# Context columns loaded for five of eight chunks, and the decayed sum moved in time

### What is the reference?

```python
energy = jnp.einsum('bcn,bmn->bcm', x1, x2)          # x1 = layernorm(x), x2 = context
attn = jax.nn.softmax(energy, axis=-1)
attn = attn / (RENORM_EPS + attn.sum(axis=1, keepdims=True))
x_r = jnp.einsum('bcm,bmn->bcn', attn, x1_2)         # x1_2 = context
t = x1 - (jnp.einsum('oc,bcn->bon', conv_w, x_r) + conv_b[None, :, None])
...
K = jax.nn.sigmoid(decay)
def scan_fn(s, xt):
    s = K * s + xt                                   # over the context, from zero
    return (s, s)
```

### What does the change do?

- For chunk 1 (tiles 4 to 7) the odd sample is loaded by columns too, from a new input `ctxO` that the host lays out. Its four T steps (j = 4 to 7) fall away. Five of a pair's eight column chunks are loaded now, each 1 MB, in four buffers instead of three; 8 MB more are loaded in all.
- The loads are in another order: for pair 0 first what the energies need, with rows for sums and O behind the loads of pair 1. Each load waits only for the chunk that it overwrites.
- The decayed sum of a pair runs up to one pair later, and a part of it stands behind the softmax's small steps.
- The making of the decay weights is moved behind the first pairs' normalisation.
- In the tail, "N" (next columns) and its ScalarE copy come ahead of the exponentials; S leaves the tail's front, to the places in `ROWS_OUT`.

```diff
-    cT = sb("cT", [P, 3, KC, 512])
+    cT = sb("cT", [P, 4, KC, 512])
...
+    TS = [0, 1, 2, 3, 8, 9, 10, 11, 12]
+    NT = len(TS)
+    PLACE = {(0, 0): 0, (1, 0): 1, (1, 1): 2, (2, 0): 3, (3, 0): 4}
...
+    BEFORE = {1: [(0, 0), (0, 1), (0, 2)], 2: [(1, 0), (1, 1), (1, 2)], 3: [(2, 0), (2, 1), (2, 2), (2, 3)],
+              4: [(3, 1), (3, 2), (3, 3)], 5: [(4, 1), (4, 2), (4, 3), (5, 0)], 6: [(5, 2), (5, 3), (6, 0), (6, 1)],
+              7: [(7, 0), (7, 1), (7, 2)]}
+    BEHIND = {1: [(0, 3)], 2: [(1, 3)], 3: [(3, 0)], 4: [(4, 0)], 5: [(5, 1)], 6: [(6, 2), (6, 3)], 7: [(7, 3)]}
+    ROWS_OUT = {(1, 15): 0, (2, 15): 1, (3, 12): 2, (4, 9): 3, (5, 8): 4, (6, 6): 5, (7, 1): 6}
...
                 yield ("E", p, j)
-                if j + LEAD < STEPS:
+                if j + LEAD in TS:
                     yield ("T", p, j + LEAD)
                 if p >= 1 and j >= 4:
                     yield ("O", p - 1, j - 4)
+                if p == 0 and j in (1, 5):
+                    yield ("W", 0, j // 5)
+                if (p, j) in ROWS_OUT:
+                    yield ("S", ROWS_OUT[p, j], 0)
             for j in range(LEAD + 1):
                 if p >= 1:
                     yield ("O", p - 1, 9 + j)
                 if j == 0:
-                    yield ("S", p, 0)
                     if p + 1 < NP:
                         yield ("N", p + 1, 0)
+                    yield ("X", p, 0)
                 elif p + 1 < NP:
                     yield ("T", p + 1, j - 1)
+                if (p, STEPS + j) in ROWS_OUT:
+                    yield ("S", ROWS_OUT[p, STEPS + j], 0)
             yield ("A", p, 0)
...
             def rows(b, c):
+                p = b // 2
+                if p >= 2:
+                    sp.wait_ge(s_o, 4 * (p - 2) + c + 1)
+                    sp.wait_ge(s_acc, 4 * (p - 2) + c + 1)
...
+            def columns(b, c):
+                p, h = b // 2, b % 2
+                q = piece(p, c, h)
+                if q >= 4:
+                    old = next(k for k, v in PLACE.items() if v == (q - 4) % 5)
+                    sp.wait_ge(s_en, 4 * ((q - 4) // 5) + old[0] + 1)
...
             sp.dma_start(g.X[:, 0:FIRST, :], xv[:, 0:FIRST, :]).then_inc(s_x[0], 16)
             rows(1, 0)
             columns(0, 0)
+            columns(0, 1)
+            columns(1, 1)
+            rows(1, 2)
+            columns(0, 2)
+            rows(1, 3)
+            sp.dma_start(g.X[:, FIRST:NP, :], xv[:, FIRST:NP, :]).then_inc(s_x[1], 16)
+            columns(0, 3)
...
+            rows(3, 0)
+            columns(2, 0)
             rows(0, 0)
...
+            columns(2, 1)
+            columns(3, 1)
+            rows(0, 1)
+            rows(1, 1)
+            rows(3, 2)
+            columns(2, 2)
+            rows(3, 3)
+            rows(0, 2)
+            rows(0, 3)
+            rows(2, 0)
+            columns(2, 3)
+            for b, c in ((3, 1), (2, 1), (2, 2), (2, 3)):
+                rows(b, c)
+            for p in range(2, NP):
+                a, b = 2 * p, 2 * p + 1
+                rows(b, 0)
+                columns(a, 0)
+                columns(a, 1)
+                rows(a, 0)
+                columns(b, 1)
+                rows(a, 1)
+                rows(b, 2)
+                columns(a, 2)
+                rows(b, 3)
+                rows(b, 1)
+                rows(a, 2)
+                rows(a, 3)
+                columns(a, 3)
...
             for p in range(NP):
+                if p == 0:
+                    part_max(0, 0)
+                    decay_columns()
+                    part_max(0, 1)
+                    normal(1, range(FIRST, NP))
+                else:
+                    take_a2(p - 1)
+                    if p == 1:
+                        inverse(1, range(FIRST, NP))
+                        normalise(FIRST)
+                    for n, (pair, chunk) in enumerate(BEFORE[p]):
+                        weighted_sum(pair, chunk)
+                        if n in (1, 2):
+                            part_max(p, n - 1)
+                part_max(p, 2)
+                soft_max(p)
                 if p >= 1:
-                    take_a2(p - 1)
-                for c in range(4):
-                    weighted_sum(p, c)
-                    if c < 3:
-                        part_max(p, c)
-                soft_max(p)
-                if p + FIRST < NP:
-                    normalise(p + FIRST)
-                if p >= 1:
+                    if p + FIRST < NP:
+                        normalise(p + FIRST)
+                    for pair, chunk in BEHIND[p]:
+                        weighted_sum(pair, chunk)
                     dve.wait_ge(s_xnt, p)
                     take_out(p - 1)
```

More of the change, by code:

```diff
@@ L335, in phase_a @@
     s_t, s_tc = sem("ctT_psum"), sem("ctT")
-    s_cT = [sem(f"cT{i}") for i in range(3)]
+    s_cT = [sem(f"cT{i}") for i in range(4)]
     s_en, s_mx, s_exp, s_cws, s_a2p, s_a2 = (sem(n) for n in ("energy", "max", "exp", "cws", "a2_psum", "a2"))
@@ L345, in cols, with piece @@
         return 512 if c < 3 else ML
+    TS = [0, 1, 2, 3, 8, 9, 10, 11, 12]
+    NT = len(TS)
+    PLACE = {(0, 0): 0, (1, 0): 1, (1, 1): 2, (2, 0): 3, (3, 0): 4}
+    def piece(p, c, h):
+        return 5 * p + PLACE[c, h]
+    BEFORE = {1: [(0, 0), (0, 1), (0, 2)], 2: [(1, 0), (1, 1), (1, 2)], 3: [(2, 0), (2, 1), (2, 2), (2, 3)],
[3 more added lines that the diff above has]
+    ROWS_OUT = {(1, 15): 0, (2, 15): 1, (3, 12): 2, (4, 9): 3, (5, 8): 4, (6, 6): 5, (7, 1): 6}
     def pe_order():
@@ L370, in pe_order @@
             yield ("O", NP - 1, i)
+            if i == 6:
+                yield ("S", NP - 1, 0)
     with nc.Block() as block:
@@ L383, in rows @@
                     sp.dma_start(ctx[0:ML, b % 4, MF, :], w["ctx"][b, MF * P:M, :]).then_inc(s_ctx[b % 4][3], 16)
[L385 to L398, removed]
+            def columns(b, c):
[4 more added lines that the diff above has]
+                    sp.wait_ge(s_en, 4 * ((q - 4) // 5) + old[0] + 1)
+                src = w["ctxT"][p].rearrange("k n m -> n k m")[:, :, 512 * c:512 * c + cols(c)] if h == 0 else \
+                    w["ctxO"][p].rearrange("k n m -> n k m")
+                sp.dma_start(cT[:, q % 4, :, 0:cols(c)], src).then_inc(s_cT[q % 4], 16)
             sp.dma_start(g.X[:, 0:FIRST, :], xv[:, 0:FIRST, :]).then_inc(s_x[0], 16)
@@ L402, in _ @@
             columns(0, 0)
-            rows(0, 0)
-            sp.dma_start(g.X[:, FIRST:NP, :], xv[:, FIRST:NP, :]).then_inc(s_x[1], 16)
-            for p in range(NP):
-                if p >= 1:
[L407 to L422, removed]
+            columns(0, 1)
@@ new lines, in _ @@
+            columns(1, 1)
[4 more added lines that the diff above has]
+            columns(0, 3)
+            sp.wait_ge(s_pch, 1)
+            for h in range(2):
+                sp.dma_start(cw[h * T:(h + 1) * T, h * T:(h + 1) * T], w["conv_wT"]).then_inc(s_cw, 16)
+            for n, src in enumerate((w["conv_b"], w["bn_gamma"], w["bn_beta"])):
+                for h in range(2):
+                    sp.dma_start(vec[h * T:(h + 1) * T, n:n + 1], src.rearrange("(c o) -> c o", o=1)).then_inc(s_cw, 16)
@@ L447, in _ @@
             ch.link(nc.vector.reciprocal(kk[:, 0:1], kk[:, 1:2]))
[L448 to L454, removed]
             def normal(q, pairs):
@@ L468, in normal, with inverse @@
                 nc.vector.tensor_scalar(sd[:, lot], mv[:, lot, 1], LN_EPS, None, ALU.add).then_inc(s_stat, 1)
+            def inverse(q, pairs):
+                lot = slice(pairs[0], pairs[-1] + 1)
                 dve.wait_ge(s_sd, q + 1)
@@ L476, in _, with decay_columns @@
             normal(0, range(FIRST))
+            inverse(0, range(FIRST))
             for p in range(FIRST):
                 normalise(p)
+            dve.wait_ge(s_wz, 1)
+            dve.wait_ge(s_used, 2)
+            nc.vector.tensor_tensor_scan(wrow[:, T - 1:], bc(kk[:, 0:1], P, M), bc(g.ones[:, 0:1], P, M), 0.0,
+                                         ALU.mult, ALU.add).then_inc(s_wr, 1)
+            nc.vector.memset(wk[:, 0, 0:1], 0.0)
+            nc.vector.tensor_copy(wk[:, 0, 1:MF], bc(kk[:, 0:1], P, MF - 1))
+            nc.vector.memset(wk[:, 1, 1:MF], 1.0)
+            dve.wait_ge(s_wr, 1)
+            nc.vector.tensor_reduce(g.wtot[:], wrow[:, T - 1:], AX.X, ALU.add).then_inc(s_wt, 1)
             dve.wait_ge(s_wp, 1)
             nc.vector.tensor_copy(wrev[:, 0:2], out[:, 0:2]).then_inc(s_wc, 1)
[L482 to L489, removed]
+            def decay_columns():
+                dve.wait_ge(s_wf, 1)
+                nc.vector.tensor_copy(wcol[:, MF:MT], out[:, 17:18]).then_inc(s_wc, 1)
+                nc.vector.tensor_copy(wk[:, 1, 0:1], out[:, 16:17]).then_inc(s_wc, 1)
+                dve.wait_ge(s_wc, 3)
+                ch.link(nc.vector.tensor_tensor_scan(wcol[:, MF - 1::-1], wk[:, 0, :], wk[:, 1, :], 0.0,
+                                                     ALU.mult, ALU.add))
```

(83 more changed lines are left out.)

### What did one profiled run look like?

One profiled execution on the slowest core, in us unless ns is written; L12 is line 12 of the kernel. 1 busy time (PEld: TensorE's weight loads), 2 busy tenths in 40 slices (PEclk: granted clock), 3 DMA queues, 4 the chain that ended last, 5 costly groups with the idle time before them and its releaser, 6 DMA issues. The chain is left out here.

```text
span 1132.4 us, 12781 instructions
## 1 busy us (share of the span) xinstructions
PE 949.9 (84%) x4623; PEld 478.2 (42%) x4623; DVE 656.0 (58%) x1235; ACT 408.9 (36%) x716; POOL 108.1 (10%) x131
## 2 busy tenths in 40 slices
PE   4799999999947799999985877537998769999994
PEld 2334443444414455555531333224454336444443
DVE  6677656766644244355326798848899746222225
ACT  2322222222222657555434877423343331111110
POOL 2000000000020000000001002550000000233320
PEclk8899999999978899999976998768999879999997
DMA  9956886678007011200002000044000034222226
GB/s 348 378 192 233 319 311 225 234 275 342 7 1 297 1 75 65 85 1 1 1 1 68 1 1 1 0 163 210 1 1 1 1 121 180 74 94 92 87 74 232
DMA packets 39503, 135.59 MB, mean 120 GB/s; under 512 B 8545, under 2 KB 8673, under 8 KB 30482
## 3 DMA queue, kind: packets, MB, share of 16 engines
q1 hardware_dynamic: 35618, 122.72, 28.4%
q0 software_dynamic: 3680, 12.06, 3.2%
q10 hardware_dynamic: 144, 0.00, 0.0%
HBM read 124.55 MB, written 10.23 MB: 119 GB/s over the span
## 5 line engine op out<-in xcount | busy, mean ns | idle before, releaser
L504 DVE SCALAR_TENSOR_TENSOR a_acc<-a_ctx,a_wcol,a_acc 128x1024 f32<-128x1024 f32 x96 | 123.3, 1284 | 3.4
L633 ACT ACTIVATE a_ctT<-a_ring 128x512 f32<-128x512 f32 (+1 forms) x104 | 60.4, 582 | 152.9 <-PE a_ring L681 140.5
L721 PE MATMUL a_out<-a_ctx,a_a 128*64 128x512 f32 (+1 forms) x416 | 108.0, 615 | 2.7 <-DVE a_a L542 2.7
L706 PE MATMUL a_en<-a_cT,a_xnT 128*64 128x512 f32 (+1 forms) x256 | 106.8, 516 | 0.7 <-issue 0.7
L706 PE MATMUL a_en<-a_ctT,a_xnT 128*64 128x512 f32 (+1 forms) x256 | 106.9, 516 | 0.0
L2195 PE MATMUL f_a<-exp_all,exp_raw 128*128 x184 | 86.5, 594 | 1.7 <-ACT exp_raw L2111 1.7
L893 DVE TENSOR_REDUCE b_nmax<-b_sc 128x1 f32<-128x512 f32 x64 | 41.2, 685 | 66.1 <-PE b_sc L1068 66.1
L681 PEld LDWEIGHTS a_ring<-ident,a_ctx 128*128 128x128 f32 x384 | 42.4, 146 | 84.8 <-issue 44.1
L681 PE MATMUL a_ring<-ident,a_ctx 128*128 128x128 f32 x384 | 65.3, 296 | 9.2 <-DMA a_ctx<-in_ctx 8.1
L967 ACT ACTIVATE b_wts<-b_sc,b_nmax 128x512 f32<-128x512 f32 x64 | 43.6, 692 | 20.4 <-DVE b_nmax L893 20.4
L1078 PE MATMUL b_ring<-ident,b_wts 128*128 128x128 f32 x256 | 37.6, 287 | 13.7 <-ACT b_wts L967 13.6
(11 more groups left out here) (385 smaller groups left out, 1758.3 us busy)
## 6 DMA issues: line engine op xcount, KB each, us to landing
a_ctx<-in_ctx SPq DMA_DIRECT2D x48, 1024.0 KB, 7.2
a_cT<-in_ctxT SPq DMA_DIRECT2D x24, 1024.0 KB, 9.7
exp_all<-in_mr SPq DMA_DIRECT2D x8, 1536.0 KB, 16.6
b_tern_raw<-in_f SPq DMA_DIRECT2D x4, 2048.0 KB, 7.5
exp_all<-yrows SPq DMA_DIRECT2D x8, 512.0 KB, 8.1
a_ctx<-in_ctx SPq DMA_DIRECT2D x16, 130.0 KB
xrows<-exp_raw SPq DMA_DIRECT2D x8, 256.0 KB, 2.0
out<-X SPq DMA_DIRECT2D x8, 256.0 KB, 2.4
```

The lines of the kernel that those rows point to most:

```text
L504: ins = nc.vector.scalar_tensor_tensor(acc[rows], src, wcol[rows, i:i + 1], acc[rows], ALU.mult, ALU.add)
L633: nc.scalar.activation(ctT[:, n % 4, 0:m], ring[n % 2][:, 0:m], ACT.Copy).then_inc(s_tc, 1)
L706: last = nc.tensor.matmul(en[h * T:(h + 1) * T, 512 * c:512 * c + cols(c)], xnT[:, k, h * T:(h + 1) * T], rhs, start=(k == 0), stop=(k == ...
L721: last = nc.tensor.matmul(out[h * T:(h + 1) * T, :], a2[0:rows, p % 2, i, h * T:(h + 1) * T], ctx[0:rows, (2 * p + h) % 4, i, :], start=(i ...
```

### How fast was the old version?

| what | us |
|---|---|
| median of three runs (1129.36 to 1132.67) | 1130.16 |
| the profiled execution: its own time; its span | 1134.12; 1132.4 |
| PE busy in the span | 949.9 |
| PE busy in the stretch 56.27 to 320.00 (263.73 long) | 261.02 |
| DVE busy in the same stretch | 172.67 |
| share of DMA time used in it; rate | 0.62; 230 GB/s |
| the same in 25 to 60 us | 1.01; 375 GB/s |
| decayed sum on DVE, 96 multiply-adds of 1284 ns | 123.3 |
| 384 transposes of 128x128 on PE, busy | 65.3 |
| first energies of pair 1 start; those four pairs later | 56.27; 203.44 |

### What happened to the run time?

About level: a run takes 0.37% more time than it did.

The changed kernel takes 1135.47 us (median of eight runs, 1133.99 to 1139.04) against 1131.89 us for the kernel before (eight runs): a ratio of 1.0037, 95% interval 1.0022 to 1.0052. It is 3.6 us slower. The profiled execution took 1137.68 us.

What follows compares the result with a forecast made beforehand. PE was taken to bound the phase, loads only its first 50 us. Gains of 18 and 14.6 us make 33; less 5 of waits and perhaps 2 of clock leaves 26: 1104 us, 1094 to 1120 in 8 of 10 cases.

Steps and rivals of the forecast that it cites:

- The price of a T step: On PE, a step with T takes 2.45 us, without 1.72; each of 32 dropped saves 0.73 us, 23.4 in all.
- The early start: At the phase's start, pair 0 needs seven 1 MB pieces and no sum, so pair 1 could start near 36, not 56.27.
- That the sum fits only just into 4.62 us of idle VectorE: In the tail, the sum's part behind the softmax, 4.6 to 6.4 us, goes into DVE's 4.62 us idle before `take_out`.
- The step that failed: In pairs 4 to 6, PE waits 1 to 2.3 us each for the scaled attention, 5 us in all.
- The clock: After PE's waits in pairs 4 to 6, a lower granted clock costs perhaps 2 us.
- By pair 2 the gain: At chunk 2 of pair 2's energies, start near 91 instead of 109.3: 18 us gained by then.
- The forecast bound: Loads bind early: rows for pair 2's second T group come after 29.75 MB and land near 84 us.
- the forecast's sum without waits: Over the phase, 18 us by pair 2 plus 14.6 in pairs 3 to 7, in all 33 us gained.
- The side that was named for a slower end: Loads late through several pairs, DVE behind in pairs 5 and 6, waits lower the clock: 1136 us; slower given 0.04.

### Why was the prediction wrong?

The forecast was 1104 us, 26 us faster; the kernel came out 3.6 us slower.

**The main cause.** Each pair ends in a tail, in which the softmax of the pair is made. In the tails of pairs 3 to 6 two moves of the change stand in series on one chain: maximum, exponentials, small steps, decayed sum, reading of the attention output, scaled attention, next energies on PE. The exponentials stand behind the copy of the next pair's columns on ScalarE and start 2.0 to 3.9 us late; the sum's part behind the softmax adds 5.5 us or more on VectorE. PE waits 4.12, 4.12, 4.66 and 4.63 us, 17.5 in all, and then works for four microseconds or more at half clock. With the exponentials alone put back ahead of the copy the kernel took 1113.6 us instead of 1135.5, and the waits fell to 7.2 us in all. With that part of the sum alone cut to 8 columns it took 1114.1 us; with both 1109.1 us. So the order on ScalarE, with the sum behind it, turned a gain of 19 us (1132.8 to 1113.6) into a loss.

**What was right.** The price of a T step (the four transposes that were dropped 32 times): 0.73 us forecast; steps are 2.45 us with it and 1.71 us without after the change, and a pair without a wait takes 34.0 us instead of 36.8. The early start: pair 1 begins at 39.6 us instead of 56.3; the forecast was near 36 (it counted seven loads of 1 MB for pair 0; the last one that pair 0 needs ends at 8.25 MB). That the sum fits only just into 4.62 us of idle VectorE, and that pairs 4 to 6 would wait for it: the place was right.

**The step that failed.** "In pairs 4 to 6 PE should wait 1 to 2.3 us each for the scaled attention, 5 us in all." It has no term for the exponentials, as if they started where they did before. The diff moves them behind the next columns (N, the transposes of the next pair's normalised x, and their copy), and that was not priced. Two terms were missing: 2.0 to 2.3 us in pairs 4 to 6 for the late exponentials (3.9 us in pair 3, where the column sums also stand ahead of N on PE, so that this pair waits too), and 0.9 us in pairs 3 to 5, where a multiply-add of the sum meets a GpSimd addition. With the exponentials alone put back, pair 4 waited 1.87 us, the 0.9 among them; 2.3 more give 4.2, measured 4.12. In pair 3 it is 0.24 + 3.9 = 4.1, measured 4.12. The forecast's own numbers do not give its 1 to 2.3 us either: a sum of 4.6 to 6.4 us, less 4.62 of idle time, with PE back 1.8 us sooner, makes 1.8 to 3.6. With the exponentials put back these three pairs waited 1.87, 2.40 and 2.65 us.

**The clock was undersized.** 2 us were allowed for it. A pair with a wait of 4.12 us took 40.69 us, one without 33.99: 2.6 us beyond the wait itself. Over the four pairs that is about 10 us. It is not proportional: after a wait of 1.87 us the clock stayed at 2.4 GHz, and the pair took only that wait longer (35.94 us). That is why putting the exponentials back gave so much. Counted from one start of the A products (which turn the exponentials into rows, once a pair) to the next, its 22 us are 10.4 us of these waits, 6.8 us of half clock behind them, 2.1 us gained by pair 2 (the waits for the column sums are gone there), and 3.0 us between A of pair 7 and the phase's end. These last 3.0 us come from no shorter wait: both kernels wait 2.82 us there, and behind it the clock is at 0.50 in the changed kernel and at 1.00 in the other (28 of the last products take 9.19 and 6.23 us). Why, no run shows.

**The start and the end were oversized.** By pair 2 the gain was to be 18 us; it was 12.9 (A of pair 2 at 114.16 instead of 127.08). The forecast bound, rows for the second T group of pair 2 landing at 84 us, did not bind. What did were the rows for its first group, four microseconds later than the same count of bytes gives (71.86 instead of 67.8; why is not shown), and 2.6 us of waits for the decayed sum in the tails of pairs 1 and 2. The last column sums, put in the middle of the last O steps (attention times context rows), now take 1.9 us there, and those O steps run 1.7 us longer, more of them at the low clock: 3.6 us from A of pair 7 to the phase's end, not forecast. Even with the exponentials put back and the sum cut the phase ended only 27.2 us earlier than before, where the forecast's sum without waits was 33.

The misses add up. The forecast for the phase was a gain of 26 us. Against it stand 12.5 us more of waits (17.5 for 5), 8 of clock (10 for 2), 5 by pair 2, 3.6 at the end, and 0.5 of T steps (14.1 for 14.6 in pairs 3 to 7). Together they are 30 us, and the phase of the changed kernel ends 4.2 us later than before.

**The side that was named for a slower end** (loads late through several pairs, VectorE behind, 1136 us) was not what happened. After 72 us PE waits for no load in the phase. The 8 MB more of loads cost the middle of the phase nothing that the trace shows. The 1136 us named for that side are nearly the 1135.5 measured; that is luck, since another mechanism made them.

### What carries over to other kernels?

When an engine takes its instructions in order, follow the chain through every engine after a reordering, and see what a ready instruction now stands behind: a short copy ahead of the exponentials cost 22 us of 1135, although the copy takes 0.6 us, because it waited for PE first. Idle time is a budget that can be spent once: in the kernel before, late exponentials left the pairs at 36.8 us, and the sum without late exponentials left waits of 0.2 to 2.7 us; both together broke it. A wait after which the clock falls costs more than its length, so microseconds shaved off a 4 us wait can be worth more than themselves: here 10.4 us of waits taken away brought 6.8 us of clock with them.

### What did the runs show of the hardware?

A VectorE instruction and a GpSimd addition can slow each other when both work on on-chip memory. In pair 3 of the kernel before three multiply-adds took 3.92 us (1.28 each), and GpSimd's addition took 1.27 us with no part of the sum beside it. In the changed kernel they meet. Pair 4, then pair 5:

```profile
187.26 1.71 POOL L482 TENSOR_TENSOR X<-X,a_xt 128x512 f32<-128x512 f32 x1 [38.98 <-DVE a_xt L515]
187.88 2.17 DVE L559 SCALAR_TENSOR_TENSOR a_acc<-a_ctx,a_wcol,a_acc 128x1024 f32<-128x1024 f32 x1
```

```profile
227.92 1.28 DVE L559 SCALAR_TENSOR_TENSOR a_acc<-a_ctx,a_wcol,a_acc 128x1024 f32<-128x1024 f32 x1
228.08 2.24 POOL L482 TENSOR_TENSOR X<-X,a_xt 128x512 f32<-128x512 f32 x1 [39.12 <-DVE a_xt L515]
229.23 2.17 DVE L559 SCALAR_TENSOR_TENSOR a_acc<-a_ctx,a_wcol,a_acc 128x1024 f32<-128x1024 f32 x1
```

In pair 5 the first multiply-add starts ahead of the addition and takes its usual 1.28 us; the addition behind it takes 2.24 us instead of 1.27, and the next multiply-add, behind the addition, 2.17 instead of 1.28. In pair 4 the addition starts beside the sum's first product (L557, until 187.84) and takes 1.71 us; the multiply-add that follows takes 2.17. The Trainium skill ("SBUF — State Buffer", section "Who interferes with whom") says that a VectorE instruction with two inputs in SBUF contends with a GpSimd instruction that reads SBUF, and calls the ports that they share an exclusive lock. The trace agrees in kind: in pair 4 the addition ends at 188.97, 1.09 us after the multiply-add's start, and the multiply-add is 0.89 us longer. No run took the addition away alone.

The granted clock after a wait of PE, as the changed kernel and the one with the exponentials first have it: a wait of 1.87 us left it at 1.00, one of 2.40 us brought 0.59 in the next 4 us, waits of 4.12 and more 0.50. These are cases and no threshold: a wait of 2.82 us was followed by 0.50 in the changed kernel and by 1.00 in the other.
